# A graph network of four layers: node stages with norms from column scalars, and a counting loop that loads its bank offsets from a table

### What does this kernel compute?

```python
def _norm(x): return jnp.sqrt(jnp.sum(x * x, axis=1, keepdims=True))
f = h + EPS                                     # EPS 1e-15, CLIP 0.98
f = f * CLIP / jnp.maximum(CLIP, _norm(f))
fn = _norm(f)
p = jnp.tanh(fn) * f / fn
p = p + EPS
p = p * CLIP / jnp.maximum(CLIP, _norm(p))
Mp = p @ W
pn = _norm(p)
atan_norm = jnp.arctanh(jnp.clip(sqrt_c * pn, -0.9, 0.9))
t = Mp * atan_norm / pn / sqrt_c
t = t * clip2 / jnp.maximum(clip2, _norm(t))    # clip2 = CLIP / sqrt_c
tn = _norm(t)
hh = jnp.tanh(sqrt_c * tn) / sqrt_c / tn * t
...                                             # attention over the edges, from pairs of hh
g = hh + EPS
g = g * CLIP / jnp.maximum(CLIP, _norm(g))
gn = _norm(g)
log_h = jnp.arctanh(jnp.clip(sqrt_c * gn, -0.9, 0.9)) * g / gn
...                                             # sum over the edges, elu, then
z = z * clip3 / jnp.maximum(clip3, _norm(z))    # clip3 = CLIP / sqrt_c
h_prime = jnp.tanh(sqrt_c * _norm(z)) * z / sqrt_c / _norm(z)
```

### What was edited?

In `edge_tables` DVE no longer packs words. It writes two tables: `newest`, one number for each batch (the last window plus one), and `places`, for each item the offset of its bank in PSUM in elements. In `counts` PE loads `newest` into one register and the batch's eight `places` into eight registers with one instruction, and the matmul's address comes from its register over a flat view of the banks.

In the node stages a scaled row's norm is the old norm times the scale, worked out on columns, so only the unscaled matrices are squared and summed; the scales are gathered in columns and applied once. ACT's tanh waits for a column instead of a root. For hh + EPS the norm is the root of nu, with a floor. PE turns v as soon as it is written, without waiting for y1, and the turns, copies and products hand over bank by bank. ACT copies the first turned matrix ahead of the logs. c is loaded ahead of x. The diff, cut:

```diff
+GW = 4
+BANK_BITS = 9
+assert BANK == 1 << BANK_BITS
...
-                then(TS(top[:, :], banki[:, BATCH - 1:NITEM:BATCH], 3, None, ALU.arith_shift_right))
-                then(TS(top[:, :], top[:, :], 3 * BATCH, None, ALU.logical_shift_left))
-                then(TS(banki[:, :], banki[:, :], BATCH - 1, None, ALU.bitwise_and))
-                for i in range(2, BATCH):
-                    then(V.memset(octal[:, i:i + 1], float(8**i)))
-                then(V.tensor_copy(bankf[:, :, :].rearrange("p a b -> p (a b)"), banki[:, :]))
-                then(TT(bankf[:, :, :], bankf[:, :, :], octal[:, :].unsqueeze(1).to_broadcast([1, NBATCH, BATCH]), ALU.mult))
-                then(V.tensor_reduce(word[:, :], bankf[:, :, :], AX.X, ALU.add))
-                then(V.tensor_copy(k["batches"][:, :], word[:, :]))
-                then(TT(k["batches"][:, :], k["batches"][:, :], top[:, :], ALU.bitwise_or))
+                then(TS(k["newest"][:, :], last_w[:, BATCH - 1:NITEM:BATCH], 1.0, None, ALU.add))
+                then(TS(banki[:, :], banki[:, :], 2 * GW - 1, None, ALU.bitwise_and))
+                then(TS(k["places"][:, :], banki[:, :], BANK_BITS, None, ALU.logical_shift_left))
...
+                sp.dma_start(c1, d["c"].unsqueeze(0).to_broadcast([P, 1])).then_inc(loaded, 16)
                 sp.dma_start(x[:, :, :], d["x"].rearrange("(b p) f -> p b f", p=P)).then_inc(loaded, 16)
-                sp.dma_start(c1, d["c"].unsqueeze(0).to_broadcast([P, 1])).then_inc(loaded, 16)
...
+                def limited(scale, norm, limit):
+
+                    then(TS(scale, norm, limit, None, ALU.max))
+                    then(V.reciprocal(scale, scale))
+                    then(TS(scale, scale, limit, None, ALU.mult))
+
+                def small_and_log(name):
+                    then(TS(y, pn, rc, None, ALU.mult))
+                    then(TS(y, y, 0.9, -0.9, ALU.min, ALU.max), name)
+                    artanh_small(nc, then, small, y, t1, t2)
+                    then(V.reciprocal(lim, pn))
+                    answered()
+                    artanh_pick(nc, then, at, y, lnp, lnm, small, t1)
+                    then(TT(at, at, lim, ALU.mult))
+
                 dve.wait_ge(loaded, 48)
-                then(nc.vector.tensor_scalar(v[:, :, :], x[:, :, :], EPS, None, ALU.add), "c")
+                then(TS(v[:, :, :], x[:, :, :], EPS, None, ALU.add))
                 norm_sq(nc, then, ss, v[:, :, :], sq, "f_sq")
                 answered()
+                then(V.reciprocal(irc, rc))
+                then(TS(c2lim, irc, CLIP, None, ALU.mult))
+                then(TS(cc[:, 4:5], irc, -2.0, None, ALU.mult))
                 answered()
-                then(nc.vector.reciprocal(irc, rc))
-                then(nc.vector.tensor_scalar(c2lim, irc, CLIP, None, ALU.mult))
-                then(nc.vector.tensor_scalar(cc[:, 4:5], irc, -2.0, None, ALU.mult))
-                limit_norm(nc, then, v[:, :, :], nr, t1, CLIP)
-                norm_sq(nc, then, ss, v[:, :, :], sq, "fn_sq")
+
+                limited(by, nr, CLIP)
+                then(TT(pn, nr, by, ALU.mult), "fn")
+                then(V.reciprocal(t1, pn))
+                then(TT(by, by, t1, ALU.mult))
                 answered()
-                then(nc.vector.reciprocal(t1, nr))
-                then(nc.vector.tensor_tensor(t1, t1, th, ALU.mult))
-                then(nc.vector.tensor_tensor(v[:, :, :], v[:, :, :], spread(t1), ALU.mult))
-                then(nc.vector.tensor_scalar(v[:, :, :], v[:, :, :], EPS, None, ALU.add))
-                norm_sq(nc, then, ss, v[:, :, :], sq, "p_sq")
-                answered()
-                limit_norm(nc, then, v[:, :, :], nr, t1, CLIP)
-                norm_sq(nc, then, ss, v[:, :, :], sq, "pn_sq")
...
+                limited(by, th, CLIP)
+                then(TT(pn, th, by, ALU.mult))
+                small_and_log("y1")
+                then(TT(at, at, by, ALU.mult))
+                then(TS(at, at, irc, None, ALU.mult))
                 for g in range(4):
+                    dve.wait_ge(prod, g + 1)
                     lo, hi = 8 * g, min(NBK, 8 * g + 8)
-                    then(nc.vector.tensor_tensor(
-                        u[:, lo:hi, :], pt[:, g, 0:(hi - lo) * F].rearrange("p (b f) -> p b f", f=F),
-                        t1[:, lo:hi].unsqueeze(2).to_broadcast([P, hi - lo, F]), ALU.mult))
+                    then(TT(u[:, lo:hi, :], pt[:, g, 0:(hi - lo) * F].rearrange("p (b f) -> p b f", f=F),
+                            at[:, lo:hi].unsqueeze(2).to_broadcast([P, hi - lo, F]), ALU.mult))
...
+                limited(by, nr, c2lim)
+                then(TT(pn, nr, by, ALU.mult), "tn")
+                then(V.reciprocal(t1, pn))
+                then(TT(by, by, t1, ALU.mult))
+                then(TS(by, by, irc, None, ALU.mult))
...
+                then(TT(by, by, th, ALU.mult))
+                then(TT(u[:, :, :], u[:, :, :], spread(by), ALU.mult))
+                norm_sq(nc, then, nu, u[:, :, :], sq, "nu")
...
+                then(TS(nr, nr, EPS * F ** 0.5, None, ALU.max))
+                limited(by, nr, CLIP)
+                then(TT(pn, nr, by, ALU.mult))
+                small_and_log("y2")
+                then(TT(at, at, by, ALU.mult))
+                then(TS(at, at, rc, None, ALU.mult))
+                then(TT(k["val"][:, :, 0:F], v[:, :, :], spread(at), ALU.mult))
+                then(V.memset(k["val"][:, :, F], 1.0))
...
+                def root(name, of=ss):
+                    act.wait_ge(dsem, at_[name])
+                    nc.scalar.sqrt(nr, of).then_inc(asem, 1)
+
+                def logs(name):
+                    act.wait_ge(dsem, at_[name])
+                    nc.scalar.activation(lnp, y, ACT.Ln, bias=1.0)
+                    nc.scalar.activation(lnm, y, ACT.Ln, scale=-1.0, bias=1.0).then_inc(asem, 1)
...
+                root("f_sq")
+                act.wait_ge(dsem, at_["fn"])
+                nc.scalar.activation(th, pn, ACT.Tanh).then_inc(asem, 1)
+                logs("y1")
...
+                    act.wait_ge(turned, i + 1)
+                    nc.scalar.copy(vt[:, a:a + w], pt[0:F, i, 0:w]).then_inc(evac, 1)
+                root("t_sq")
+                act.wait_ge(dsem, at_["tn"])
+                nc.scalar.activation(th, pn, ACT.Tanh, scale=rc).then_inc(asem, 1)
+                root("nu", nu)
+                for i, (a, w) in enumerate(SPANS):
+                    act.wait_ge(aug_turned, i + 1)
+                    nc.scalar.copy(k["hT"][0:W66, 0, a:a + w], pt[0:W66, i, 0:w]).then_inc(aug_evac, 1)
+                logs("y2")
+                for i, (a, w) in enumerate(SPANS):
+                    act.wait_ge(aug_turned, NS + i + 1)
+                    nc.scalar.copy(k["hT"][0:W66, 1, a:a + w], pt[0:W66, i, 0:w]).then_inc(aug_evac, 1)
...
-                pe.wait_ge(dsem, at_["y1"])
-                turn_blocks(pe, nc, k, pt, v, F, turned)
-                pe.wait_ge(evac, 1)
-                for b in range(NBK):
-                    last = nc.tensor.matmul(pt[:, b // 8, (b % 8) * F:(b % 8 + 1) * F], vt[:, b * P:(b + 1) * P],
-                                            W[:, :], start=True, stop=True)
-                last.then_inc(prod, 1)
-                for j in range(2):
-                    pe.wait_ge(dsem, at_["aug"])
-                    if j:
-                        pe.wait_ge(aug_evac, j)
-                    turn_blocks(pe, nc, k, pt, aug[:, j], W66, aug_turned)
+
+                def turn(i, nodes, width, turned_):
+                    for b in range(4 * i, min(NBK, 4 * i + 4)):
+                        last = nc.tensor.transpose(pt[0:width, i, (b % 4) * P:(b % 4 + 1) * P], nodes[:, b, 0:width],
+                                                   k["ident"][:, :])
+                    last.then_inc(turned_, 1)
+
+                pe.wait_ge(dsem, at_["p"])
+                for i in range(NS):
+                    turn(i, v, F, turned)
+                for g in range(4):
+                    pe.wait_ge(evac, min(NS, 2 * g + 2))
+                    for b in range(8 * g, min(NBK, 8 * g + 8)):
+                        last = nc.tensor.matmul(pt[:, g, (b % 8) * F:(b % 8 + 1) * F], vt[:, b * P:(b + 1) * P],
+                                                W[:, :], start=True, stop=True)
+                    last.then_inc(prod, 1)
+                pe.wait_ge(dsem, at_["aug0"])
+                for i in range(NS):
+                    turn(i, aug[:, 0], W66, aug_turned)
+                pe.wait_ge(dsem, at_["aug1"])
+                for i in range(NS):
+                    pe.wait_ge(aug_evac, i + 1)
+                    turn(i, aug[:, 1], W66, aug_turned)
...
-                limit_norm(nc, then, v[:, :, :], nr, t1, c2lim)
-                norm_sq(nc, then, ss, v[:, :, :], t, "zn_sq")
+
+                then(nc.vector.tensor_scalar(t1, nr, c2lim, None, ALU.max))
+                then(nc.vector.reciprocal(t1, t1))
```

(71 more changed lines are left out.)

81 lines of the change are left out of this document (11 added, 70 removed).

### What did one profiled run look like?

The page is one execution under the profiler, slowest core; times in us unless marked ns, Lnnn a source line. Parts: engine busy times, 40 slices in busy tenths (PEclk is TensorE's granted clock), DMA queues, the critical chain, the costliest instruction groups (busy, mean ns, idle before and its releaser), DMA issues. The chain is left out here.

```text
span 3236.7 us, 40212 instructions
## 1 busy us (share of the span) xinstructions
PE 1996.3 (62%) x6867; PEld 991.9 (31%) x6868; DVE 2362.5 (73%) x4532; ACT 1830.5 (57%) x2347; POOL 1057.7 (33%) x984
## 2 busy tenths in 40 slices
PE   3477676617777746754884666666666666661546
PEld 1122222213222222211223333333334443430536
DVE  3788888666999967876992777777777777775544
ACT  0155555515777734435882777777778777771010
POOL 1000000000010101101321777777777777773000
PEclk8666766655555559886995777777777777775778
DMA  2133333302555549952551555555555555551616
GB/s 80 37 121 121 121 124 119 136 11 81 202 202 202 206 188 360 372 210 94 211 202 40 155 162 164 163 166 161 171 170 168 164 167 162 164 160 55 232 62 227
DMA packets 288619, 511.07 MB, mean 158 GB/s; under 512 B 39166, under 2 KB 237646, under 8 KB 272518
## 3 DMA queue, kind: packets, MB, share of 16 engines
q1 hardware_dynamic: 254694, 415.04, 36.6%
q0 software_dynamic: 26688, 54.65, 7.1%
q10 hardware_dynamic: 7200, 40.96, 3.3%
HBM read 303.06 MB, written 209.91 MB: 158 GB/s over the span
## 5 line engine op out<-in xcount | busy, mean ns | idle before, releaser
L1767 POOL DMA_INDIRECT es_got<-w,es_idx x808 | 883.2, 1093 | 347.5 <-issue 343.6
L1364 PE MATMUL acc<-src_hot,dst_hot 128*128 128x401 f16 x1008 | 351.7, 468 | 147.2 <-DVE src_hot L1341 96.2
L1902 PE MATMUL en_pv<-en_sq,avg 128*128 128x512 f32 x202 | 199.8, 1091 | 372.4 <-ACT en_sq L2009 372.4
L802 PE MATMUL pd_dn<-hT,pd_lhs 66*128 66x512 f32 (+1 forms) x350 | 282.8, 989 | 104.7 <-DVE pd_m L858 94.5
L1341 DVE TENSOR_SCALAR src_hot<-iota,col_key 128x400 f16<-128x400 f16 x1008 | 321.3, 319 | 0.0
L1339 DVE TENSOR_SCALAR dst_hot<-iota_blk,row_key 128x128 f16<-128x128 f16 x1008 | 253.6, 252 | 81.0 <-PE acc L1364 80.5
L1393 ACT COPY cbuf<-acc 128x401 f32<-128x401 f32 x200 | 98.6, 493 | 225.8 <-PE acc L1364 211.7
L1364 PEld LDWEIGHTS acc<-src_hot,dst_hot 128*128 128x128 f16 x1008 | 102.0, 101 | 396.9 <-issue 392.6
L2037 ACT COPY es_rows<-es_rp 128x512 f32<-128x512 f32 x202 | 118.4, 586 | 172.2 <-PE es_rp L1884 171.0
L1965 DVE TENSOR_TENSOR es_lg<-es_dn,es_w2p 128x512 f32<-128x512 f32 x101 | 69.5, 688 | 199.3 <-PE es_w2p L1858 197.0
L1034 PE MATMUL ns_acc<-ns_w,ns_val 128*65 128x512 f32 (+1 forms) x350 | 158.9, 604 | 68.4 <-DVE ns_w L994 68.4
(11 more groups left out here) (494 smaller groups left out, 4770.9 us busy)
## 6 DMA issues: line engine op xcount, KB each, us to landing
rows<-es_rows SPq DMA_DIRECT2D x202, 256.0 KB, 2.7
counts_part<-cbuf SPq DMA_DIRECT2D x50, 800.0 KB, 3.7
pd_cnt<-counts_part SPq DMA_DIRECT2D x25, 1600.0 KB, 9.4
near<-pd_out SPq DMA_DIRECT2D x25, 1600.0 KB, 6.2
ns_near<-near SPq DMA_DIRECT2D x25, 1600.0 KB, 9.8
ns_cnt<-counts_part SPq DMA_DIRECT2D x25, 1600.0 KB, 6.7
ss_cnt<-counts_part SPq DMA_DIRECT2D x25, 1600.0 KB, 6.6
n_ct<-turned ACTq DMA_DIRECT2D x50, 800.0 KB, 6.1
```

The lines of the kernel that those rows point to most:

```text
L802: nc.tensor.matmul(dn[:, i, 0:w], lhs[:, s, :], k["hT"][0:W66, 0, a:a + w], start=True, stop=True).then_inc(prods, 1)
L1364: last = nc.tensor.matmul(acc[:, bass.ds(banks[i], 1), 0:PART + 1], dst_hot[:, s, i, :], src_hot[:, s, i, 0:PART + 1], start=False, stop=F ...
L1767: pool.indirect_dma_start(got[:, s, t, half * 2 * F:(half + 1) * 2 * F], None, d["w23"], bass.IndirectOffsetOnAxis(ap=idx[:, s, half, t:t ...
L1902: nc.tensor.matmul(pv[:, :], avg[:, :], sq[:, :], start=True, stop=True).then_inc(var, 1)
```

### How long did it take before?

| | us |
|---|---|
| time, median of three runs (3232.72, 3235.49, 6258.4) | 3235.49 |
| time of the profiled execution | 3238.59 |
| its span | 3236.7 |
| counting stage, first to last weight load of L1364 | 139.2 to 635.6 |
| node stage | 648 to 752 |

### What happened to the run time?

Run time went down by 4.1%.

The changed kernel takes **3103.01 us** (median of four runs, 3102.27 to 3114.03) against 3239.68 us: ratio **0.9593**, 95% interval 0.9559 to 0.9627. It is faster by 4.1%, where "no change" was forecast as likeliest, at 3216; the time lies in the range, at the end that belonged to rival B.

The account below looks back on a forecast made before the run. PE's sequencer was taken to bound counting, and a chain of DVE, PE and ACT the node stage. Counting +38, tables −3, nodes −46.7, layer's end −7.1 gave −19 us: 3219.6 on the profiled scale, 3216 forecast, range 3070 to 3315.

Parts of the forecast that it names:

- no change: Whole kernel: likeliest case, places' words paid one by one, w from 0.13 to 0.27; 3216 us, range 3175 to 3300, chance 0.46.
- rival B: Counting: eight words for the price of one, DVE bounds at 3.17 us, 3082 us; chance 0.40 up to w = 0.13.
- PE's sequencer bounded counting: Counting: PE's own instruction stream sets the pitch, 3.94 us a batch, with DVE 0.77 us per batch below it.
- What goes: Counting, per batch: six matmuls lose their ALU_OP pairs, 1.16 us; register work in the head goes, 0.47 us.
- w = 0.18: Counting's load of places: us for each further word, between bounds of zero and 0.31; made counting +38 us.
- the forecast's own sum: Counting, PE's sequencer: 2.98 us plus 7 w a batch, lengthening of loads included; 4.24 us as forecast.
- The second load's own lengthening: Counting: delay added to the new load in each batch, estimated at 0.2 us.
- Nodes: Node stage: column work for matrix passes, earlier turn, bank-by-bank hand-over and earlier copies save 46.7 us.
- the layer's end: End of the hyperbolic layer: limit pass, norm and most of tanh go, less columns already there; −7.1 us.
- Rival D: Node stage: clock or ACT's copies shrink −46.7 to about −25, time 3238; no separate chance, included in the likeliest case.
- Tables: Stage of the tables before counting: ten steps go, three stay or come; between nothing and 4 us less, taken as −3.
- Rival C: Counting: each word a load of its own, w = 0.31, batch 5.15 us, 3330 us; decides from w over 0.27; chance 0.14.

Follow-up runs that it names:

- counting alone: Kernel before plus the change's two tables and counting loop, node stages as before: 3161.46 us, ratio 0.9754.
- the hand-over undone: Changed kernel with turns, copies and products handed over whole, first copies behind the logs, column norms kept: 3113.26 us in a single run.
- the shifted table: Changed kernel with its table of places moved by one word, loads starting 4 bytes behind a 16-byte border: 3279.59 us in a single run.
- twelve apart: Changed kernel with newest behind its batch's eight places, one load of nine words, each batch 48 bytes after the last: 3089.41 us, ratio 0.9513.
- nine apart: Changed kernel with newest behind its batch's eight places, one load of nine words, batches packed 36 bytes apart: 3220.91 us, ratio 0.9934.
- DVE was made lighter: Kernel with nine words in one aligned load, plus one 16-bit operation for a batch's eight dst_hot in place of eight: 3079.17 us, ratio 0.9489.
- POOL beside DVE: Changed kernel with half of each batch's dst_hot made by POOL and the degree copies moved from POOL to ACT: 3117.34 us, ratio 0.9595.

### Why was the prediction wrong, step by step?

- **That PE's sequencer bounded counting** was right: with fewer register instructions the pitch fell from 3.94 to 3.30 us, though the table of waits had named DVE.
- **What goes**: 1.16 + 0.47 us of a batch. With the measured load the same terms give 3.58 − 1.16 − 0.47 + 0.10 + (0.592 + 0.06) = 2.70 us for a batch without delays, and 2.65 was measured, so these terms together were right.
- **The price of a further word, w = 0.18, is the step that failed.** It measured (0.592 − 0.307) / 7 = 0.041. My number was nearly that of a word read alone (0.23); what I lacked is that a load which starts on a border of 16 bytes reads four words at once, and the table's 32 bytes for each batch put every load on one. Seven words by 0.14 by 126 batches are 123 us, against a miss of 3216 − 3103 = 113.
- **With w = 0.041 the forecast's own sum** gives 2.98 + 0.29 = 3.27 us a batch, and 3.30 was measured, which is in part luck. The second load's own lengthening, taken as 0.2, measured 0.345 (mean 0.937 against the median of 0.592). And the sum is of the sequencer alone, where DVE with its 3.17 a batch now holds PE up (168.7 us of waits) and is idle for only 11.7 us itself. So rival B's bound, DVE, holds, though at 3.30 and not at its 3.17; that the time, 3103, is B's other number (w = 0.05, about 3102, from the sequencer's sum) rests on the same luck.
- **Nodes** −46.7 forecast, −46.0 measured; **the layer's end** −7.1 and −7.0. Two of its stretches came as forecast too: 13.3 us from the first turn's start to the last product's end (forecast 13.45) and 11.1 from the first augmented turn to the stage's end (11.4). Rival D fell.
- **Tables** −3 forecast. The one profile shows −5.6, while two other kernels with the same tables, counting alone and the hand-over undone, show +1.1 and +0.6 for the stage. So a gain of 3 can't be told from what varies between runs.
- **Rival C** (a load for each word) is near what the shifted table does, but not at C's price: w is (1.942 − 0.307) / 7 = 0.234 there and a batch 4.76 us, where C begins at 0.27 and 4.90. By the forecast's own division that is the likeliest case, w from 0.13 to 0.27, and its range, 3175 to 3300, holds the 3279.59. So the forecast's price fits a table off the border, and what decided between it and B was four bytes of the address, which no row of before could show, since its loads had one word.

### What carries over to other kernels?

Where two engines blame each other, read the bound from the pitch of the innermost instruction and from what stands in the sequencer between two of them; register work between matmuls was paid in full here. When several registers are loaded at once, put the words on a 16-byte border and pad the record for it: nine words cost 0.85 us with twelve apart and mostly 2.17 with nine apart. Before a bound is lowered, work out the next one: DVE's 3.17 stood 0.77 us under the old pitch, which was the most that this change of the loop could give, and more came only after DVE was made lighter.

### What was not expected of the hardware?

- Loads of registers wait while the stores of the counts run. The DMA view of 295 to 305 us in the changed kernel (forty slices) and the two loads at 298.9 and 303.0:

```profile
DMA  0000000000000000499999999999992000000000
...
L1359 PEldq TENSOR_LOAD <-places x1: 1398/1398/1398, 298.9 to 298.9; - x1
L1359 PEldq TENSOR_LOAD <-places x1: 591/591/591, 303.0 to 303.0; - x1
```

  The load that overlaps stores at 330 to 400 GB/s lasts 1.40 us, the next one behind it 0.59. The trace shows it for all 126 loads: 48 last 0.98 to 1.88 us, and over each of them the DMA engines are busy for 0.65 of the time or more; the 78 others last at most 0.61, with the engines busy for 0.15 or less. The engines are busy for 0.40 of the stage. A kernel without the stores was not tried.
- POOL beside DVE, each writing its own 16-bit tiles, puts DVE's starts 0.28 us apart on average where they are 0.23 with POOL idle, as told above.
- The granted clock in counting rose from 0.66 to 0.88, and with the register work gone PE began to feel it. Two batches of the changed kernel, by stretch and then two neighbouring weight loads of the second:

```profile
303.00:306.00 3.00, 1.54 (x8) 0.77 (x8) 3.00 (x17) 1.77 (x4) 0.00 (x0) 1.00 0.00 0
313.50:316.30 2.80, 2.51 (x8) 1.11 (x8) 2.80 (x16) 2.43 (x6) 0.28 (x1) 0.50 0.02 9
...
314.43 0.15 PEld L1367 LDWEIGHTS acc<-src_hot,dst_hot 128*128 128x128 f16 x1 [0.18 <-issue]
314.77 0.15 PEld L1367 LDWEIGHTS acc<-src_hot,dst_hot 128*128 128x128 f16 x1 [0.19 <-issue]
```

  At 1.00, which is 2.4 GHz, the eight weight loads of a batch start within 1.05 us (median of 83 batches); at 0.50, 1.2 GHz, they are mostly 0.33 apart and take 1.99 (21 batches). In the kernel before they took 2.16 at either level (38 and 80 batches), since the register work between them was slower. This had little part in the gain, as DVE waits for PE for only 11.7 us. What raised the clock was not tested: the kernel shifted by one has the same instructions between matmuls and was granted 0.63.
